# GpSimd spreads the query rows, the last position terms are stored later, and the third normalization runs in two fused passes

## The edit

A group's three query parts are loaded once, into variant 0, and GpSimd copies them to the other eight variants (widen_q); TensorE waits for that copy. Of the position terms, the second half of stage 2 is stored only after the first maxima row has been written, and stage 3 is stored in three pieces during head 0. The loads of the MLP weights, of the other weights and of the filters move one head later, and GpSimd's splitting of the MLP weights is spread over heads 3 to 8. The third normalization becomes two passes of scalar_tensor_tensor: (y - mean) x gain, and then that x rstd + shift.

```diff
--- before.py
+++ after.py
@@ -87,7 +87,7 @@
         eng.wait_ge(sem, count)
 
 
-def norm_chunk(dve, nc, src, stats, mv, rstd, dst, sem, n, dst_free, beside_root=lambda: None):
+def norm_stats(dve, nc, src, stats, mv, rstd, sem, n):
 
     dve.nop(nofuse=True)
     for t in range(CT):
@@ -100,6 +100,11 @@
     ins.then_inc(sem["mean"], 1)
     dve.wait_ge(sem["mean"], n + 1)
     nc.vector.tensor_scalar(rstd[:, 0, :], mv[:, :, 1], EPS, None, ALU.add).then_inc(sem["var"], 1)
+
+
+def norm_chunk(dve, nc, src, stats, mv, rstd, dst, sem, n, dst_free, beside_root=lambda: None):
+
+    norm_stats(dve, nc, src, stats, mv, rstd, sem, n)
     beside_root()
     dve.wait_ge(sem["rstd"], n + 1)
     dst_free()
@@ -276,11 +281,14 @@
         q_out = [sem("q_out0"), sem("q_out1")]
         q_first = sem("q_first")
         q_rest = sem("q_rest")
+        q_cols = sem("q_cols")
         onehot_k_in = [sem("onehot_k_in0"), sem("onehot_k_in1")]
         onehot_c_in = [sem("onehot_c_in0"), sem("onehot_c_in1")]
         c_in = [sem("c_in0"), sem("c_in1")]
         k_in = [sem("k_in0"), sem("k_in1")]
         qv_in = [sem("qv_in0"), sem("qv_in1")]
+        q_rows_in = [sem("q_rows_in0"), sem("q_rows_in1")]
+        q_wide = sem("q_wide")
         wk_ok = sem("wk_ok")
         rel_pair = sem("rel_pair")
         v_one = sem("v_one")
@@ -398,6 +406,7 @@
         assert GU * 6 == 2 * GS * 5
         GROUP_K = LEAD % 5 + 5
         ROW_STORES = 16 * 4
+        LATE_STORES = 16 * 2 * H3
 
         def units(first, last):
 
@@ -463,6 +472,10 @@
 
         AT_SLOT, PROJECT_SLOT, NORM_SLOT = 64, 72, 92
 
+
+        def loads_of(n, p, q):
+
+            return 3 * (n // 2) + (3 * p + q) // 2 + 1
 
         OP_ORDER = [(s, i) for tiles in (range(5), range(5, OT)) for s in (0, 2) for i in tiles]
         OP_ORDER += [(s, i) for s in (1, 3) for i in range(OT)]
@@ -577,10 +590,12 @@
                         .rearrange("o r h t -> (r h) o t").to_broadcast([2 * R3, 3, QW])
 
                 v3 = qv[:, b, :, :].rearrange("p (i j) t -> p i j t", j=3)
-                parts = [(qv[r * HD:(r + 1) * HD, b, :, :],
-                          kq_d[1, part:part + 1, ds(n * HD, HD), q * QW:(q + 1) * QW]
-                          .rearrange("o p t -> p o t").to_broadcast([HD, NV, QW]))
-                         for r, part in enumerate((0, 1, 0))]
+                if step is not None:
+                    wait_used(sp, s_ps, step)
+                for r, part in enumerate((0, 1, 0)):
+                    sp.dma_start(qv[r * HD:(r + 1) * HD, b, 0, :],
+                                 kq_d[1, part, ds(n * HD, HD), q * QW:(q + 1) * QW]).then_inc(q_rows_in[b], 16)
+                parts = []
                 for i in range(3):
                     r = 3 * HD
                     parts.append((v3[r:r + 2 * R3, i, :, :], rows(0, i)))
@@ -588,7 +603,7 @@
                     parts.append((v3[r:r + 2 * R3, :, i, :], rows(1, i)))
                 for i, (dst, src) in enumerate(parts):
                     if step is not None:
-                        wait_used(sp, s_ps, step + i)
+                        wait_used(sp, s_ps, step + i + 1)
                     sp.dma_start(dst, src).then_inc(qv_in[b], 16)
 
             def m_through_dram(n, p, q, count):
@@ -612,19 +627,24 @@
                     if q == 2 and not last and not is_at(n, NH - 2):
                         load_c(n + 2, p, step + M_STEP)
                     if is_at(n, 0):
+                        store_rel(3, i0=q - 1, i1=q, done=q_cols)
+                    if is_at(n, 1):
                         load_mlp(q - 1, step + M_STEP + 3)
-                    if is_at(n, 1) and q == 1:
+                    if is_at(n, 2) and q == 1:
                         load_weights(sp)
-                    if is_at(n, 1) and q == 2:
+                    if is_at(n, 2) and q == 2:
                         load_transforms(sp)
-                    if is_at(n, 2):
+                    if is_at(n, 3):
                         load_filters(sp, q - 1)
-                    if is_at(n, 3) and q == 1:
+                    if is_at(n, 4) and q == 1:
                         swap_filters(sp)
                 if last:
                     return
                 load_qv(n + 1, 0, 1 - p, n * STEPS + (NQ - 1) * GS)
                 m_through_dram(n + 1, 1 - p, 0, units_to(n, "mt", NQ))
+                if is_at(n, 0):
+                    store_rel(3, i0=NQ - 1, done=q_cols)
+                    sp.wait_ge(q_cols, LATE_STORES)
 
             def store_rel(s, cols=slice(0, N), i0=0, i1=H3, done=None):
 
@@ -670,14 +690,14 @@
             load_qv(0, 0, 0)
             store_rel(1, i0=1, done=q_rest)
             store_rel(2, slice(0, N // 2))
+            sp.wait_ge(op_lo, op_done(3, OT - 1))
+            sp.wait_ge(m_out, 16)
             store_rel(2, slice(N // 2, N))
-            sp.wait_ge(op_lo, op_done(3, OT - 1))
-            store_rel(3)
-            onehot_k(1)
             sp.wait_ge(q_rest, 32)
-            sp.wait_ge(q_out[1], ROW_STORES + 32)
+            sp.wait_ge(q_out[1], ROW_STORES)
             onehot_c(1)
             load_c(1, 1)
+            onehot_k(1)
 
             def load_mlp(i, step):
                 up, dn = (("L0_conv_mlp_w1", "L0_conv_mlp_w2"), ("L1_conv_fc1_w", "L1_conv_fc2_w"))[i]
@@ -808,7 +828,16 @@
                 if c + 2 < NC:
                     norm_root(pool, nc, rstd, ln1, c + 2)
                 columns_first(c)
+            def widen_q(n, p, q):
+
+                b = (p + q) % 2
+                pool.wait_ge(q_rows_in[b], 48 * loads_of(n, p, q))
+                nc.gpsimd.tensor_copy(qv[0:3 * HD, b, 1:NV, :],
+                                      qv[0:3 * HD, b, 0:1, :].to_broadcast([3 * HD, NV - 1, QW])).then_inc(q_wide, 1)
+                pool.wait_ge(q_wide, n * NQ + q + 1)
+
             pool.wait_ge(op_ps, 4 * OT)
+            widen_q(0, 0, 0)
             pool.wait_ge(q_first, 32)
             pool.wait_ge(q_rest, 32)
             nc.gpsimd.memset(v_ext[:, :, :, HD:HD + 1], 1.0)
@@ -823,26 +852,44 @@
             copy_v(0, 0)
             copy_v(1, 1)
 
-            pool.wait_ge(q_out[1], ROW_STORES + 32)
-            pool.wait_ge(v_in, 2)
-            nc.gpsimd.memset(at_t[C2:C2 + 1, 1, :], 1.0).then_inc(at_one, 1)
-            pool.wait_ge(at_one, 1)
-            pool.wait_ge(w_mlp_in, 64)
-            for w in w_up_f + w_dn_f:
-                nc.gpsimd.tensor_scalar(w[:, :, :], w[:, :, :], WS, None, ALU.mult).then_inc(w_scaled, 1)
-            pool.wait_ge(w_scaled, 4)
-            for i in range(2):
-                for f, hi in ((w_up_f[i], w_up[i][:, :, 0, :]), (w_dn_f[i], w_dn[i][:, 0, :, :])):
+
+            def split_weights(k):
+
+                m, i, down = k // 4, k // 2 % 2, k % 2
+                f, pair = (w_dn_f[i], w_dn[i]) if down else (w_up_f[i], w_up[i])
+                hi, lo = (pair[:, 0, :, :], pair[:, 1, :, :]) if down else (pair[:, :, 0, :], pair[:, :, 1, :])
+                if m == 0:
+                    pool.wait_ge(w_mlp_in, 64)
+                    nc.gpsimd.tensor_scalar(f[:, :, :], f[:, :, :], WS, None, ALU.mult).then_inc(w_scaled, 1)
+                    pool.wait_ge(w_scaled, k + 1)
+                elif m == 1:
                     nc.gpsimd.tensor_copy(hi, f[:, :, :]).then_inc(w_hi, 1)
-            pool.wait_ge(w_hi, 4)
-            for i in range(2):
-                for f, hi, lo in ((w_up_f[i], w_up[i][:, :, 0, :], w_up[i][:, :, 1, :]),
-                                  (w_dn_f[i], w_dn[i][:, 0, :, :], w_dn[i][:, 1, :, :])):
+                    pool.wait_ge(w_hi, k - 3)
+                else:
                     nc.gpsimd.tensor_tensor(lo, f[:, :, :], hi, ALU.subtract).then_inc(w_pair, 1)
-            for i in range(1, NH // 2):
-                for p in range(2):
-                    pool.wait_ge(pv_ps, (2 * i + p - 1) * PAIRS)
-                    copy_v(2 * i + p, p)
+                    pool.wait_ge(w_pair, k - 7)
+
+            SPLIT_HEAD = 3
+
+            def period(n, p):
+                for q in range(1, NQ):
+                    widen_q(n, p, q)
+                    if SPLIT_HEAD <= n < SPLIT_HEAD + 6:
+                        split_weights(2 * (n - SPLIT_HEAD) + q - 1)
+                if n + 1 < NH:
+                    widen_q(n + 1, 1 - p, 0)
+                if n == 1:
+                    pool.wait_ge(q_cols, LATE_STORES)
+                    nc.gpsimd.memset(at_t[C2:C2 + 1, 1, :], 1.0).then_inc(at_one, 1)
+                    pool.wait_ge(at_one, 1)
+                if n + 2 < NH:
+                    pool.wait_ge(pv_ps, (n + 1) * PAIRS)
+                    copy_v(n + 2, p)
+                    pool.wait_ge(v_in, n + 3)
+
+            for i in range(NH // 2):
+                period(2 * i, 0)
+                period(2 * i + 1, 1)
 
             wait_consts(pool)
             def lo_of_hidden(c, sems, tiles=range(HM)):
@@ -1255,7 +1302,8 @@
 
                 v = (2 - s % GS // 6) * 3 + 2 - s % 3
```

(23 more changed lines are left out.)

## The program it belongs to

```python
xn = layernorm(x, ln1_g, ln1_b)
q, k, v = split_heads(xn @ qkv_w + qkv_b)            # 12 heads, hd = 16, 2304 tokens
attn = einsum('bqc,bkc->bqk', q * scale, k)
rel_h = einsum('bhwc,hkc->bhwk', r_q, Rh)            # position terms of rows and columns
rel_w = einsum('bhwc,wkc->bhwk', r_q, Rw)
attn = softmax(attn + rel_h[..., :, None] + rel_w[..., None, :])
x = shortcut + (attn @ v) @ proj_w + proj_b
x = x + gelu(layernorm(x, ln2_g, ln2_b) @ mlp_w1 + mlp_b1) @ mlp_w2 + mlp_b2
# second block
h = afno2d(layernorm(x, g1, be1)) + x                # rfft2, two small layers, irfft2
out = h + gelu(layernorm(h, g2, be2) @ fc1_w + fc1_b) @ fc2_w + fc2_b
```

## Baseline

| what | value |
|---|---|
| time, median of 3 runs (lowest to highest) | 1090.29 us (1087.57 to 1093.4) |
| the profiled execution's own time | 1092.73 us |
| its span | 1090.9 us |
| busy in the span: PE, DVE, ACT, POOL | 1014.9, 855.7, 701.4, 148.5 us |
| share of the 16 DMA engines busy, 102 to 120 us and 120 to 136 us | 0.97 and 0.82 |
| PE busy, 300 to 355 us (inside the heads) | 55.00 of 55.00 us |
| DVE busy, 300 to 355 us | 53.22 of 55.00 us |
| PE waiting for the maxima row of qv, 136 to 300 us and at its start | 12.7 us in 4 waits, longest 8.6 us |
| loads of qv from kq_d (query rows) | 108 of 216 KB |

### Profiler output for the unedited kernel

How to read it: one execution, slowest core, us unless ns; L and a number is a source line. 1 busy time by engine, 2 the same in 40 slices (tenths; PEclk the granted TensorE clock), 3 DMA queues, 4 the chain that set the end, 5 groups by cost and what they waited for, 6 DMA issues and landing times.

```text
span 1090.9 us, 36681 instructions
## 1 busy us (share of the span) xinstructions
PE 1014.9 (93%) x15948; PEld 706.6 (65%) x15948; DVE 855.7 (78%) x1729; ACT 701.4 (64%) x1004; POOL 148.5 (14%) x125
## 2 busy tenths in 40 slices
PE   5978698999999999999999999999988988988998
PEld 3555166766577676767676767777647766664665
DVE  4859688988899999999999999999626775123664
ACT  4766076777777777878777777777784543221655
POOL 4530002800000000000000000000025544000111
PEclk9985599999999999999999999999999999989999
DMA  4787988465566565655656565646300100222221
GB/s 124 207 219 206 301 165 166 74 121 102 102 108 114 99 109 98 107 100 104 104 100 107 99 109 97 110 83 103 71 13 12 46 23 24 54 67 74 78 89 55
DMA packets 88917, 113.03 MB, mean 104 GB/s; under 512 B 15277, under 2 KB 81138, under 8 KB 88565
## 3 DMA queue, kind: packets, MB, share of 16 engines
q1 hardware_dynamic: 88727, 110.68, 49.0%
q10 hardware_dynamic: 30, 0.02, 0.0%
HBM read 86.86 MB, written 23.21 MB: 101 GB/s over the span
## 4 chain that ended last, share of the span: by engine, by line
PE 70%; DVE 14%; DMA 7%; ACT 4%; issue 3%; POOL 2%; SPq 0%; DVEq 0%; ACTq 0%
PE ps L1114 37%; PE ps L1273 18%; PE ps L1109 11%; DVE mx_p L1580 3%; DVE xh L107 2%; DMA m_d<-mneg 2%; DVE stage_lo L1549 2%; POOL rstd L115 2%; DVE stats L94 2%; DMA qv<-m_d 1%; ACT hid_f L1042 1%; PE ps L1438 1%; PE ps L1127 1%; PE ps L1220 1%; DMA f_in<-u_d 1%
## 5 line engine op out<-in xcount | busy, mean ns | idle before, releaser
L1580 DVE TENSOR_REDUCE mx_p<-ps 128x1 f32<-128x464 f32 (+1 forms) x1080 | 608.3, 628 | 38.0 <-PE ps L1114 28.7
L989 ACT ACTIVATE prob<-ps 128x768 f32<-128x768 f32 x648 | 496.0, 810 | 189.2 <-PE ps L1114 188.7
L1114 PE MATMUL ps<-kc,qc 112*32 112x464 f16 (+1 forms) x4320 | 461.7, 370 | 6.8 <-issue 3.0
L1114 PE MATMUL ps<-qv,ka 113*32 113x384 f16 x5184 | 404.2, 328 | 15.9 <-DMA qv<-m_d 12.7
L1273 PE MATMUL ps<-prob,v_ext 128*32 128x384 f32 x2592 | 293.8, 487 | 2.8 <-issue 1.9
L1114 PEld LDWEIGHTS ps<-qv,ka 113*32 113x32 f16 x5184 | 212.7, 97 | 93.8 <-issue 33.5
L1114 PEld LDWEIGHTS ps<-kc,qc 112*32 112x32 f16 x4320 | 173.6, 95 | 106.4 <-DVE mx_p L1580 26.6
L1273 PEld LDWEIGHTS ps<-prob,v_ext 128*32 128x32 f32 x2592 | 116.7, 111 | 19.1 <-issue 4.4
L1109 PE MATMUL ps<-xnt_all,w_up 96*128 96x384 f16 x432 | 75.0, 326 | 2.8 <-ACT hid_f L1042 2.8
L1109 PE MATMUL ps<-w_dn,hid 128*96 128x192 f16 (+1 forms) x756 | 69.6, 252 | 7.9 <-DVE hid L1635 5.6
L1109 PEld LDWEIGHTS ps<-w_dn,hid 128*96 128x96 f16 (+1 forms) x756 | 65.2, 116 | 13.0 <-DVE hid L1635 6.4
(11 more groups left out here) (107 smaller groups left out, 803.6 us busy)
## 6 DMA issues: line engine op xcount, KB each, us to landing
qv<-rel_d SPq DMA_DIRECT2D x216, 144.0 KB
qv<-kq_d SPq DMA_DIRECT2D x108, 216.0 KB
qc<-rel_d SPq DMA_DIRECT2D x22, 216.0 KB, 4.3
xin<-in_x SPq DMA_DIRECT2D x12, 288.0 KB, 3.5
kq_d<-khl SPq DMA_DIRECT2D x24, 144.0 KB, 2.4
q_h<-kq_d SPq DMA_DIRECT2D x9, 288.0 KB, 4.5
q_w<-qw_d SPq DMA_DIRECT2D x9, 288.0 KB, 6.6
rel_d<-stage_hi SPq DMA_DIRECT2D x4, 648.0 KB, 10.4
```

The source lines that it names most:

```text
L989: nc.scalar.activation(prob[:, s4(p, s), :].rearrange("p (a b) -> p a b", a=2), ps[:, 3 + 2 * (s % 2):5 + 2 * (s % 2), 0:CW], ACT.Exp).the ...
L1114: ins = nc.tensor.matmul(ps[c:c + 32, bank, 0:w], l[:, c:c + 32], r, start=True, stop=True, tile_position=(0, c))
L1580: nc.vector.tensor_reduce(mx_p[:, q * GT + k // MP, k % MP:k % MP + 1], ps[:, slot, 0:min(MW, N - k % MP * MW)], AX, ALU.max).then_inc(uni ...
```

## Timing with the edit

Faster: a run takes 2.7% less time than it did.

The changed kernel takes 1061.59 us, the median of four runs (1058.09 to 1063.23), where the kernel before took 1090.85 us in the runs beside it. The ratio is 0.9729, with a 95% interval of 0.969 to 0.9768: 2.7% faster, about 29 us. The profiled execution took 1060.05 us with a span of 1058.2 us.

The account below looks back on a forecast made before the run. The prediction took TensorE, without idle time, to bound the heads, and saw gains elsewhere: 8 us at the start, 2 us in heads 0 and 1, 8 us in block0. Sum 18 us, so about 1072 us, range 1061 to 1084.

Parts of the forecast that it names:

- the terms: Gains forecast at three places: start of head 0 8 us, heads 0 and 1 2 us, block0 8 us; sum 18 us.
- The heads: Heads: TensorE has no idle time; only heads 0 and 1 gain, 2 us, from fewer collisions with maxima rows.
- The start: Start of head 0: first maxima row's way through DRAM falls from 15.3 to about 7.5 us, 8 us less.
- The part about the query bytes at this place: Start of head 0: most of the query bytes leave from ahead of the first maxima row, within the 8 us.
- Block0: Block0: fused first pass hides behind rstd's wait; about 1.1 us per chunk in five chunks, some 2.5 us in the last: 8 us.
- The limit named: Block0: the next residual sum also waits for the projection, so only about 1.1 us per chunk counts in five chunks.
- The rival: Heads: GpSimd's copies slow VectorE by some 10%, 36 x 0.6 = 22 us, ending near 1094 us; slower was given 0.05.

## Looking back

### Why the prediction held its range and missed the heads

The forecast was 1072 us with a range of 1061 to 1084 us, and faster as the likely direction. The time came out at 1061.59 us, inside the range and 0.6 us above its lower edge. That is the width of the range and not the sum: the terms gave 18 us, and 29 us were measured. The main cause of the gain is one that the forecast priced at 2 us: the bytes of the query rows, loaded nine times, kept the DMA queues so full in the first heads that TensorE waited. With GpSimd's copy alone put into the kernel before, it took 1077.53 us in place of 1092.02 us; with the nine-fold loads alone put back into the changed kernel, it took 1077.04 us in place of 1061.59 us. Either way that is about 15 of the 29 us.

- **The heads, the step that failed.** The forecast began with "inside the heads TensorE has no idle time, so fewer bytes for qv gain nothing there by themselves" and allowed 2 us for heads 0 and 1. Measured: 16.2 us, 12.5 of them in the first eight groups. The sentence was true from about 308 us on, where a group takes 18.15 us with or without the bytes, apart from single groups up to 1.7 us longer. It was false for the first three heads, of which the forecast had priced two, by collisions of the maxima row alone: groups of up to 21.87 us stood there, 3.7 us above the undisturbed one. TensorE's waits for the maxima row came to 4.1 us between 136.1 and 300 us. Idle time without a releaser, another 4.1 us, and slower stretches made up the rest. In the longest group, from 170.4 to 192.3 us, TensorE stood idle for 1.9 us up to 187.56 us, and from 189.5 to 192.3 us the granted clock was 0.50 of full speed, the lower of its two levels (1.2 GHz), where 1.00 is the usual figure inside the heads. The matmul behind the idle time, and the stretch around the slow one (us; PE, PEld, DVE, ACT and POOL busy; granted clock, DMA share, GB/s):

```profile
187.56 0.52 PE L1273 MATMUL ps<-prob,v_ext 128*32 128x384 f32 x2 [1.90 <-issue]
```

```profile
190.00:197.00 7.00, 7.00 (x115) 5.18 (x111) 5.67 (x11) 4.35 (x6) 7.00 (x3) 0.83 0.03 8
```

- **The start, right in size, but with another limit.** Forecast 8 us from moving stores out from ahead of the first maxima row, with 7.5 us left for its way through DRAM, "as nothing else can run on TensorE". From the issue of that row to the first scores it was 15.4 us before and 6.6 us after, 8.8 us less, of which 2.0 us were hidden by a later begin of the maxima phase in the profiled execution. But something else does run: TensorE has 7.36 us of matmuls for the next group's maxima, before and after, and only the 8.62 us that it then waited could be gained. All of it was, and the 6.6 us are now set by those matmuls and not by the transfers, so what the held-back store cost the second transfer isn't shown, and a shorter way would bring nothing more. The cause is the order of the stores: with the copy alone both transfers still took 15.9 us. The part about the query bytes at this place was wrong, since they changed nothing there.
- **Block0, right in mechanism, a little small.** Forecast 8 us, 1.1 us for each of five chunks because the next residual sum also waits for the projection, and 2.5 us in the last. Measured 9.7 us: 7.3 us over five chunks (0.5 to 2.4 us each) and 2.5 us behind the last sum. The limit named is what the trace shows: in three of the chunks VectorE now waits 1.12 to 1.18 us for the projection. With the fused normalization alone the five chunks took the same 88.8 us. But the 2.5 us behind the last sum were not there with it (168.9 us against 169.1 us before), so that they equal the forecast for the last chunk is luck as far as the runs show.
- **The rival, GpSimd slowing VectorE in the heads, did not happen.** VectorE's maxima took 628 ns before and after, and its busy time from 300 to 355 us is 53.22 us in both. The copy took 5.3 us, where 5.9 us were estimated. The Trainium skill says in "SBUF — State Buffer", section "Who interferes with whom", that a VectorE instruction with at most one SBUF input outside the two-port modes does not contend with GpSimd; these maxima read PSUM, and the trace agrees. The same section says that one with two SBUF inputs does contend with a GpSimd instruction that reads SBUF. Here too the trace agrees: in block0 four fused instructions took 1.40 us with GpSimd idle and 2.61 us beside its work on hid; beside rstd, where GpSimd reads only four elements of a partition, they took 1.40 us as well.

What the bytes do is shown in part. In the changed kernel the same number of bytes loaded besides into a tile that nothing reads cost 7.3 and 7.8 us in two timings, and twice as many cost 71 us. The first two are not clear of noise each by itself, and a part of them is the sync engine, which then issued maxima rows late (1.2 and 3.3 us in the two profiles); the third is far beyond both (5.2 us issued late). So enough load on the queues holds TensorE up by itself, and the largest single wait is shown: the 1.5 KB maxima row, which took 1.2 us on a quiet queue, took 6.1 us with the queues full, and with twice the bytes TensorE waited 30.2 us for it in all. But the same bytes unread cost only half of the 15.4 us that the nine-fold loads cost, or less; the rest is not explained. It may lie in the form of the loads (one of nine copies against pieces of one, six and two) or in the idle time without a releaser, which the single unread load did not show in its two profiles and the double one did, with 19.3 us. That this idle time is late instructions was argued and not shown: in the kernel with nine-fold loads TensorE stopped at 237.5 us between two of four matmuls of one call, with the queues fully busy up to 238 us and a DMA share of 0.35 and then 0.09 in the next 2 us, and packets of the instruction queues ran at 236.5 to 237 and 238 to 238.5 us, ahead of its return at 239.57 us; the trace doesn't say for which engine they were. The Trainium skill states in "Runtime: NRT & Kernel Launch", section "Instruction fetch mechanics", that a sequencer fetches instructions in blocks of 16 KiB through a DMA queue of its own; the trace has two instruction queues, and the larger one moved 125 packets and 2.05 MB in both kernels, about 16 KB a packet.

### What to carry to other kernels

A kernel whose bounding engine is fully busy in most stages can still lose time to DMA bytes in the stages where other loads meet them: measure the repeated unit (here the group, 18.15 us) stage by stage against its best, and price each excess, before calling a stage bound by its engine. Copying on an idle engine can be cheaper, as it was here, than loading the same rows again when a small transfer on the critical path shares the queues. A gain seen in one stage need not be left at the end: with the nine-fold rows and the fused normalization in both, moving the stores and loads brought the first scores from 134.2 to 125.0 us, but the heads were 4.3 us longer in those two profiles, and the medians lie only 3.3 us apart (1077.04 us against 1080.37 us), which is not clear of noise.

### What the runs showed of the hardware

- TensorE can stop in the middle of a call in which it waits for nothing: 2.07 us between the first and the second of four matmuls, with the nine-fold loads put back. It stopped at 237.5 us, and the DMA engines were fully busy from 235 to 238 us. No engine or semaphore is named as the releaser.
- The cost of DMA load here is far from linear. With GpSimd's copy in place, eight further copies of the query rows that DMA loads for each group and nothing reads cost 7 to 8 us, sixteen cost 71 us; the mean DMA share from 160 to 300 us was 0.63 and 0.65 in the two profiles with eight and 0.80 with sixteen.
- GpSimd copied 48 partitions of 6144 half-precision elements, with the source read again eight times, in 5.30 us, 0.86 ns for each element of a partition.
